# Two attentions and two gated layers on one core: the second attention's transposed outputs take the values' PSUM bank in five steps, and the expert layer's sum stands two positions earlier

## The chip, the cores and the metric

The kernel runs on one core of a Trainium2 chip. The metric is the device time of one execution in microseconds (us), as the median of several runs; the profiled execution is a further run with its own time.

## The reference, cut to what matters

The input is 32 sequences of 256 tokens and 128 features. Four residual layers follow each other: an attention of 16 heads, an expert layer (per sequence the adapter of the expert that reconstructs the input best, on top of a shared matrix), a causal attention with rotary positions, and a gated channel mix.

```python
x = x + attention(layernorm(x))                  # layer 0, 16 heads of 8
x = x + expert(layernorm(x))                     # per sequence: argmin over 8 experts
x = x + causal_attention_with_rope(layernorm(x)) # layer 1, 16 heads of 8
x = x + r * ((relu(xk @ W_k.T) ** 2) @ W_v.T)    # gated mix with the previous token
...
h = relu(x @ Wd1[e] + bd1[e]); recon = h @ Wd2[e] + bd2[e]      # for all 8 experts
idx = argmin(mean((recon - x) ** 2))                             # one expert per sequence
a = relu(x @ Wa_down[idx] + ba_down[idx])
y = x @ W_base + b_base + a @ Wa_up[idx] + ba_up[idx]
```

## The kernel before, in words

The kernel is a software pipeline, written by hand. Its items are the 32 sequences of the first attention and then the 32 of the second, 64 in all. A step g works on several items at once: it computes the probabilities of item g, the score maxima of item g+2, the projections of item g+4 and the output of item g-1; beside these it serves the expert layer for sequences g-2 to g-5 and the gated mix for sequences g-34 to g-36. Steps 32 and later have the causal attention as their item 0 (`S.kind() == 1`). Five of these, steps 32 to 36, still hold the expert layer's end for sequences 27 to 31 (`S.ffn(-5)`).

A step of the second kind has 12 positions. At each, TensorE scores one chunk for the maxima (`score_a`, into the banks a0 and a1; below a0 to a11 by position) and one for the probabilities (`score_b`, b0 to b11); VectorE reduces the one to maxima, ScalarE takes the exponential of the other, and GpSimd masks it. All other work of the step is put at a position by the table `AT`, a number for each name, and each engine issues its instructions in that order and in no other. Within a position the order is that of the engine's `step` function. A wait therefore holds back everything behind it on its engine.

Eight PSUM banks hold everything that TensorE writes: a0, a1, b0, b1 for the scores, o for the attention's outputs, and m0, m1 and mt for all the rest. An instruction that writes a bank waits until its former content is read. In steps 32 to 36 these functions matter:

- `project_v` (L1183, position 4) writes the values of the next item into m0; `move_values` on ScalarE (L687, position 5, behind exponential 5) moves them to SBUF and signals `v_ready`.
- `transpose_out` (L1228, position 6, called TOUT in the table) transposes the outputs of the item before, 512 columns, into the bank that `out_bank` names: mt in steps of the second kind. `divide` on VectorE (L850 and L859, position 7) reads them and signals `normed`.
- `f_project_up` (L1322 and L1324, position 8, F_UP) writes the expert layer's sum into mt, so it waits for `normed`. `f_update` on VectorE (L920, position 9, F_UPDATE) adds it to the residual and signals `f_x_updated`.
- `m_project_kr` (L1354 and L1356, position 9, in steps 35 and on) and `f_hidden_units` (L1274, position 10, in steps up to 34) write mt again, so they wait for `f_x_updated`.
- `m_transpose_x` (L1336, position 8, in steps 34 and on) writes m0; `transpose_x` (L1138, position 0 of the next step) writes m0 too.
- On the SP queue, in this order within a step: the loads of the stacks, `carry_max` (L366, waits for `move_max` on ScalarE, L656, position 8), `load_adapter` (L376 to L379, four loads of one expert's matrices, which wait for `f_project_up` of the sequence before), and the stores of the parts. `f_project_down` (L1311, position 1 of the next step) waits for the four loads.

Of the kernel before, what the change touches and what calls it, by code (L numbers as in the profile page):

```python
# [11 lines left out]
NT = T // P  # L12
# [10 lines left out]
class Batch:  # L23
# [9 lines left out]
    def before(self, k):  # L33
        return Batch(self.b - k) if self.b >= k else None
# [23 lines left out]
class Step:  # L58
# [10 lines left out]

    def table(self):  # L70
        return 2 if self.g > 2 * NB else self.kind()

    def remainder(self):

        return self.item(4) if self.kind() == 0 else self.item(3) if self.g > NB else None
# [42 lines left out]
class Layer:  # L118
# [23 lines left out]
    def probs_at(self, n, c):  # L142
# [14 lines left out]
         STATS=2, F_MOMENTS=3, CENTRE=4, COSINES=6, ROPE_SUM=7, F_EXPERT=6, DIVIDE=8, F_UPDATE=9,  # L157
         F_STATS=10, F_BIAS=12, UPDATE=13, F_CENTRE=14,
         M_MIXED=None, M_GATE=None, M_CENTRE=None, M_STATS=None,
         F_HID=0, MOVE_X=2, OUT=3, F_MOVE_X=4, MOVE_Q=5, MOVE_K=6, SWAP=5, MOVE_MAX=6, ROUND1=7, ROUND2=9, MOVE_BACK=10,  # L160
         F_RELU=13, MOVE_V=14, M_ACT=None, M_SQUARE=None, M_MOVE_X=None,
         SPLIT=0, RSTD=3, BIAS=12, SINES=6, REST1=8, REST2=10, F_RSTD=12, M_RSTD=None, M_DELTA=None),
    dict(TX=0, F_DOWN=1, F_GRAM=1, F_TX=2, M_V=2, LAST_PV=2, QK=3, F_LOSS=3, V=4, TOUT=6, TMAX=7, F_UP=8, M_TX=8,
         TBACK=10, M_KR=9, F_H=10, Y=11, PV_AFTER=3,
         M_STATS=0, STATS=1, F_STATS=1, M_CENTRE=4, F_MOMENTS=2, M_GATE=3, M_MIXED=6, F_EXPERT=4, COSINES=5,
         F_CENTRE=6, DIVIDE=7, ROPE_SUM=8, F_UPDATE=9, CENTRE=9, F_BIAS=11, UPDATE=11,
         M_SQUARE=0, MOVE_X=1, F_HID=2, OUT=3, F_MOVE_X=3, SWAP=4, MOVE_Q=4, MOVE_K=4, MOVE_V=5, MOVE_MAX=8,
         M_MOVE_X=9, ROUND1=9, MOVE_BACK=10, M_ACT=10, ROUND2=11, F_RELU=11,
         REST2=0, M_DELTA=1, F_RSTD=4, SPLIT=3, SINES=5, RSTD=6, M_RSTD=2, REST1=10, BIAS=11),
# [1 line left out]
    dict(dict.fromkeys(("TX", "F_DOWN", "F_GRAM", "F_TX", "LAST_PV", "QK", "F_LOSS", "V", "TOUT", "TMAX", "F_UP",  # L171
                        "TBACK", "F_H", "Y", "STATS", "F_STATS", "F_MOMENTS", "F_EXPERT", "COSINES", "F_CENTRE",
                        "DIVIDE", "ROPE_SUM", "F_UPDATE", "CENTRE", "F_BIAS", "UPDATE", "MOVE_X", "F_HID", "OUT",
# [7 lines left out]
def network(nc, a, out, x_sb, w, mem, column):  # L181
# [4 lines left out]
    NORM, PROJECT, LOAD, SCORE, CARRY, DONE = 5, 4, 3, 2, 1, -1  # L186
# [4 lines left out]
    with ctx:  # L191
# [6 lines left out]
        def bank(nm):  # L198
            return ctx.enter_context(nc.psum_tensor(nm, [P, 512], F32))
# [60 lines left out]
        bank_o, m0, m1, mt = bank("o"), bank("m0"), bank("m1"), bank("mt")  # L260

        layers = []
        for index in range(2):
# [18 lines left out]
        m_v_in_psum, m_gated_ready, m_result_ready, m_stored = map(  # L282
            sem, ("m_v_in_psum", "m_gated_ready", "m_result_ready", "m_stored"))
# [33 lines left out]
            return ps[:, :].rearrange("p (h c) -> p h c", c=2 * HD)  # L317

        def out_bank(S):
            return m0 if S.kind() == 0 else mt  # L320

        def kr_bank(S):
            return bank_a[0] if S.table() == 2 else mt
# [450 lines left out]
        def _(dve):  # L774
# [129 lines left out]
            def f_expert(f):  # L904
                n = f.n % 2
                dve.wait_ge(f_loss_in_psum, f.count())
                nc.vector.tensor_tensor(f_negloss[:, n, :], mt[0:1, 0:E], w["neg_bias_loss"][:, :], ALU.add)\
                    .then_inc(f_loss_moved, 1)
                dve.wait_ge(f_loss_moved, f.count())
                dve.sem_inc(apart, 1)  # L910
                nc.vector.max(f_best8[:, n, :], f_negloss[:, n, :]).then_inc(f_best_found, 1)
                dve.wait_ge(f_best_found, f.count())
                dve.sem_inc(apart, 1)
                nc.vector.max_index(f_best_at[:, n, :], f_best8[:, n, :], f_negloss[:, n, :])\
                    .then_inc(f_expert_known, 1)
# [44 lines left out]
            def step(S):  # L960
                at = AT[S.table()]
                scored, head, done = S.item(SCORE), S.item(PROJECT), S.item(DONE)
                for p in range(positions(S)):
# [16 lines left out]
                    if p == at["F_EXPERT"] and S.ffn(-4):  # L980
                        f_expert(S.ffn(-4))
                    if p == at["F_CENTRE"] and S.ffn(-2):
                        f_centre(S.ffn(-2))
                    if p == at["ROPE_SUM"] and head and head.layer.causal:
                        rope_sum(head)
                    if p == at["DIVIDE"] and done:
                        divide(done, out_bank(S))
# [68 lines left out]
        def _(pe):  # L1056
# [70 lines left out]
            def transpose_x(it, S):  # L1127
                sig = it.layer.sig
                if it.place() == 0:
                    pe.wait_ge(ident_loaded, 16)  # L1130
                pe.wait_ge(sig.xn_done, it.count(NT))

                if S.item(0):
                    pe.wait_ge(S.item(0).layer.sig.v_ready, S.item(0).count(NT))
                if S.mix(-3):
                    pe.wait_ge(m_xnT_ready, S.mix(-3).count())
                for t in range(NT):
                    mm = nc.tensor.transpose(m0[:, t * P:(t + 1) * P], xn[:, it.n % 2, t, :], w["ident"][:, :])  # L1138
                mm.then_inc(sig.xnT_in_psum, 1)
# [70 lines left out]
            def transpose_out(it, S):  # L1210
                sig = it.layer.sig
                pe.wait_ge(sig.out_moved, it.count())
                ps = out_bank(S)
                if S.kind() == 0:

                    pe.wait_ge(S.item(CARRY).layer.sig.maxT_ready, S.item(CARRY).count())
                else:

                    if S.ffn(-4):
                        pe.wait_ge(f_loss_moved, S.ffn(-4).count())  # L1220
                    if S.ffn(-6):
                        pe.wait_ge(f_x_updated, S.ffn(-6).count())
                    if S.mix(-4):
                        pe.wait_ge(m_gated_ready, S.mix(-4).count())
                for t in range(NT):
                    for region in range(2):
                        at = (t * 2 + region) * P
                        mm = nc.tensor.transpose(ps[:, at:at + P], outT[:, region, t * P:(t + 1) * P],  # L1228
                                                 w["ident"][:, :])
                mm.then_inc(sig.out_in_psum, 1)  # L1230
# [83 lines left out]
            def f_project_up(f, S):  # L1314
                pe.wait_ge(f_hid_ready, f.count())

                if S.ffn(-4):
                    pe.wait_ge(f_loss_moved, S.ffn(-4).count())
                if S.kind() == 1:
                    pe.wait_ge(S.item(DONE).layer.sig.normed, S.item(DONE).count())  # L1320
                for t in range(NT):
                    nc.tensor.matmul(mt[:, t * P:(t + 1) * P], f_xnT[:, f.n, t * P:(t + 1) * P],  # L1322
                                     w["w_base"][:, :], start=True, stop=False)
                    mm = nc.tensor.matmul(mt[:, t * P:(t + 1) * P], f_hidT[:, t * P:(t + 1) * P], f_up[:, :],  # L1324
                                          start=False, stop=True)
                mm.then_inc(f_y_in_psum, 1)

            def m_transpose_x(m, S):
                pe.wait_ge(m_xn_done, m.count(NT))

                if S.item(CARRY):
                    pe.wait_ge(S.item(CARRY).layer.sig.v_ready, S.item(CARRY).count(NT))
                if S.mix(-3):
                    pe.wait_ge(m_xnT_ready, S.mix(-3).count())
                for t in range(NT):
                    mm = nc.tensor.transpose(m0[:, t * P:(t + 1) * P], m_xn[:, t, :], w["ident"][:, :])  # L1336
                mm.then_inc(m_xnT_in_psum, 1)

            def m_project_kr(m, S):
                ps = kr_bank(S)  # L1340
                pe.wait_ge(m_mixed_ready, m.count(2))
                if S.table() == 2:

                    pe.wait_ge(layers[1].sig.a_maxed, NB * layers[1].NA)
                    pe.wait_ge(m_tanh_ready, m.before(1).count())
                else:

                    if S.ffn(-5):
                        pe.wait_ge(f_x_updated, S.ffn(-5).count())
                    if S.item(DONE):  # L1350
                        pe.wait_ge(S.item(DONE).layer.sig.normed, S.item(DONE).count())
                    if S.mix(-4):
                        pe.wait_ge(m_gated_ready, S.mix(-4).count())
                nc.tensor.matmul(ps[:, 0:T], w["w_kT"][:, :], m_mixed[:, 1, :], start=True, stop=True)  # L1354
                for t in range(NT):
                    mm = nc.tensor.matmul(ps[:, T + t * P:T + (t + 1) * P], m_mixed[:, 0, t * P:(t + 1) * P],  # L1356
                                          w["w_rT"][:, :], start=True, stop=True)
                mm.then_inc(m_kr_in_psum, 1)
# [12 lines left out]
            def step(S):  # L1371
                at = AT[S.table()]
                it, scored, head, done = S.item(0), S.item(SCORE), S.item(PROJECT), S.item(DONE)
                for p in range(positions(S)):
                    if p == at["TX"] and head:
                        transpose_x(head, S)
# [18 lines left out]
                    if p == at["TOUT"] and done:  # L1395
                        transpose_out(done, S)
# [162 lines left out]
```

## Time and profile before

| what | us |
|---|---|
| median of 3 runs | 1186.44 (1185.82 to 1188.58) |
| the profiled execution | 1181.86 |
| its span, first to last instruction | 1180.2 |
| TensorE busy in it | 1130.0 (96%) |
| VectorE busy | 952.5 (81%) |
| ScalarE busy | 815.2 (69%) |
| GpSimd busy | 588.1 (50%) |

The span leaves 1.7 us of the profiled execution's time outside the first and last instruction. The steps are read from the timeline of TensorE: each step of the second kind begins with `transpose_x` (L1138), and `transpose_out` (L1228) stands at its position 6. Steps 32 to 36 lie between 643 us and 741 us of the span. In a timeline the first number of a row is the start, the second how long the merged instructions were under way; TensorE's instructions overlap, so distances are taken from start to start.

### The profile page before, as it was taken

What the parts mean: (1) busy time and instruction counts of PE and PEld (TensorE: products, weight loads), DVE (VectorE), ACT (ScalarE), POOL (GpSimd) and SP (SyncE); (2) the same over time, 40 slices, a digit from 0 to 9 for tenths busy, and PEclk for the clock granted to TensorE, in tenths of its full rate; (3) what the DMA queues carried; (4) which work ended last, traced back from release to release, by engine and by line L of the source; (5) the groups of instructions that cost most, each with busy time, mean ns of one, the idle gap of its engine ahead of it and who ended that gap; (6) DMA issues with size and microseconds to landing.
All of it is one profiled execution on the core that took longest, in us unless ns stands there. A gap on an engine that the chain in (4) does not pass through costs nothing. (4 is left out here: it accounts for less than half of the span.)

```text
span 1180.2 us, 37303 instructions
## 1 busy us (share of the span) xinstructions
PE 1130.0 (96%) x13132; PEld 809.1 (69%) x13132; DVE 952.5 (81%) x2399; ACT 815.2 (69%) x1793; POOL 588.1 (50%) x1131
## 2 busy tenths in 40 slices
PE   3999999999999999999999998999999999999995
PEld 2466677677777777777666676777777777777664
DVE  4878888888888888888886777889889998888753
ACT  2278767777777777767766666777777777777672
POOL 4433233232333323233232666777777777777662
PEclk9999999999999999999999999999999999999998
DMA  5865443434434343443424234445454555454400
GB/s 148 215 154 143 101 109 87 114 84 104 101 86 117 89 103 94 94 108 83 115 69 115 71 97 94 111 116 122 119 122 117 128 128 124 112 126 118 98 17 18
DMA packets 113707, 126.06 MB, mean 107 GB/s; under 512 B 15697, under 2 KB 103922, under 8 KB 104306
## 3 DMA queue, kind: packets, MB, share of 16 engines
q1 hardware_dynamic: 113090, 123.41, 43.2%
q8 instruction: 105, 1.72, 0.7%
q14 instruction: 80, 0.66, 0.2%
q10 hardware_dynamic: 432, 0.27, 0.1%
HBM read 84.32 MB, written 37.75 MB: 103 GB/s over the span
## 5 line engine op out<-in xcount | busy, mean ns | idle before, releaser
L593 ACT ACTIVATE probs<-b 128x512 f32<-128x512 f32 x896 | 530.0, 597 | 279.3 <-PE b L1097 275.1
L783 DVE TENSOR_REDUCE negmax<-a 128x2 f32<-128x512 f32 (+1 forms) x896 | 600.8, 682 | 126.4 <-PE a L1074 118.3
L1074 PE MATMUL a<-kstack,qstack 72*128 72x256 bf16 (+1 forms) x2048 | 353.5, 265 | 12.9 <-DMA kstack<-parts_scratch 9.3
L1097 PE MATMUL b<-qstack,kstack 75*128 75x256 bf16 (+1 forms) x2048 | 344.4, 259 | 2.2 <-ACT probs L593 1.8
L1074 PEld LDWEIGHTS a<-kstack,qstack 72*128 72x128 bf16 x2048 | 174.2, 99 | 123.2 <-DVE negmax L783 49.2
L1120 PE MATMUL o<-probs,vpad 128*32 128x256 f32 (+1 forms) x4096 | 246.7, 358 | 2.1 <-POOL probs L461 2.1
L461 POOL TENSOR_SCALAR_AFFINE_SELECT probs<-probs 128x256 f32<-128x256 f32 (+1 forms) x384 | 184.4, 489 | 80.9 <-ACT probs L593 77.8
L1097 PEld LDWEIGHTS b<-qstack,kstack 75*128 75x128 bf16 x2048 | 182.2, 97 | 27.4 <-ACT probs L593 5.3
L472 POOL TENSOR_TENSOR resid<-qk,parts 128x512 f32<-128x512 f32 x64 | 76.1, 1189 | 187.8 <-ACT parts L642 187.7
L1120 PEld LDWEIGHTS o<-probs,vpad 128*32 128x32 f32 x4096 | 109.3, 109 | 81.0 <-issue 16.2
L1071 PE MATMUL a<-mask,ident_bf 128*128 128x256 bf16 (+1 forms) x384 | 119.4, 311 | 2.2 <-DMA kstack<-parts_scratch 2.2
L478 POOL TENSOR_TENSOR parts<-resid,parts 128x512 bf16<-128x512 f32 x64 | 74.0, 1156 | 32.4 <-ACT parts L647 32.4
L487 POOL CAST mparts<-negmax 128x32 bf16<-128x32 f32 x64 | 13.4, 209 | 99.1 <-DVE negmax L783 99.1
L1071 PEld LDWEIGHTS a<-mask,ident_bf 128*128 128x128 bf16 x384 | 37.4, 97 | 25.7 <-issue 8.5
L502 POOL TENSOR_SCALAR vareps<-meanvar 128x2 f32<-128x2 f32 x64 | 18.0, 282 | 73.4 <-DVE meanvar L799 73.4
L525 POOL TENSOR_TENSOR roped<-roped,w_late 128x512 f32<-128x512 f32 x32 | 34.8, 1089 | 36.6 <-ACT roped L635 36.6
L506 POOL TENSOR_TENSOR rstd<-vareps,w_first 128x2 f32<-128x2 f32 x64 | 46.0, 720 | 11.7 <-POOL vareps L502 7.5
L868 DVE TENSOR_TENSOR x_sb<-m,x_sb 128x256 f32<-128x256 f32 x64 | 26.9, 420 | 29.5 <-PE m L1250 29.5
L642 ACT ACTIVATE parts<-qk 128x512 bf16<-128x512 f32 x64 | 40.0, 626 | 14.1 <-DVE qk L844 13.8
L647 ACT ACTIVATE parts<-resid 128x512 bf16<-128x512 f32 x64 | 41.1, 642 | 9.0 <-POOL resid L472 9.0
L821 DVE TENSOR_SCALAR xn<-x_sb,meanvar,rstd 128x128 f32<-128x128 f32 x128 | 38.9, 346 | 6.5 <-POOL rstd L506 6.5
L1288 PE MATMUL mt<-f_hx 128*32 128x32 f32 (+1 forms) x2048 | 42.9, 236 | 0.0
(137 smaller groups left out, 1684.5 us busy)
## 6 DMA issues: line engine op xcount, KB each, us to landing
qstack<-parts_scratch SPq DMA_DIRECT2D x192, 192.0 KB
kstack<-parts_scratch SPq DMA_DIRECT2D x192, 192.0 KB
parts_scratch<-parts SPq DMA_DIRECT2D x64, 384.0 KB, 2.6
parts_scratch<-parts SPq DMA_DIRECT2D x64, 128.0 KB, 2.5
out_dram<-x_sb SPq DMA_DIRECT2D x32, 128.0 KB, 7.0
x_sb<-in_x_dram SPq DMA_DIRECT2D x7, 512.0 KB, 4.2
qstack<-maxT SPq DMA_DIRECT2D x64, 24.0 KB
w_late<-in_w_late_dram SPq DMA_DIRECT2D x2, 672.5 KB, 5.7
```

Source lines behind the costliest of these rows:

```text
L461: nc.gpsimd.affine_select(out=tile, in_=tile, compare_op=ALU.is_ge, fill=0.0, base=0, pattern=[[0, n], [1, P]], channel_multiplier=-1)\
L472: nc.gpsimd.tensor_tensor(resid[:, :, :], qk[:, :, :], parts[:, 0::NPART, :], ALU.subtract).then_inc(sig.part_taken, 1)
L478: nc.gpsimd.tensor_tensor(parts[:, 2::NPART, :], resid[:, :, :], parts[:, 1::NPART, :], ALU.subtract).then_inc(sig.parts_ready, 1)
L506: nc.gpsimd.tensor_tensor(inverse[:, n, :], spread[:, n, :], w["neghalf"][:, 0:NT], ALU.pow)\
L593: nc.scalar.activation(probs[:, layer.probs_at(it.n, c), :], bank_b[c % 2][:, :], ACT.Exp)\
L647: nc.scalar.activation(parts[:, 1::NPART, :], resid[:, :, :], ACT.Copy).then_inc(sig.part_rounded, 1)
L783: nc.vector.tensor_reduce(out=negmax[:, it.n % 2, qt, heads[0]:heads[-1] + 1], in_=bank_a[c % 2][:, :].rearrange("p (h k) -> p h k", k=key ...
L1071: nc.tensor.matmul(masked, w["ident_bf"][:, :], w["mask"][:, 0:len(heads), :], start=True, stop=False, skip_group_check=True)
L1074: mm = nc.tensor.matmul(ps[:, i * keys:(i + 1) * keys], qstack[0:KROWS, it.n, h * T + qt * P:h * T + qt * P + P], kstack[0:KROWS, it.n, h ...
L1097: mm = nc.tensor.matmul(bank_b[c % 2][:, i * nq:(i + 1) * nq], kstack[0:KROWS + MROWS, it.n, h * T + kt * P:h * T + kt * P + P], qstack[0: ...
L1120: mm = nc.tensor.matmul(bank_o[32 * j:32 * j + 32, region * T + q0:(region + 1) * T], vpad[:, it.n % 2, kt, h * 32:(h + 1) * 32], probs[:, ...
L1288: mm = nc.tensor.matmul(mt[e * HE:(e + 1) * HE, g * GW + lo:g * GW + lo + width], f_hx[:, n, t, own:own + HE], f_hx[:, n, t, at:at + width ...
```

## The change

In the steps where `shares()` holds (32 to 36), `transpose_out` writes m0, the bank of the values, and waits for `v_ready` in place of the waits that freed mt. The sum `f_project_up` goes from position 8 to position 6, right behind `transpose_out`, and no longer waits for `normed`; `f_update` goes from position 9 to position 7 on VectorE, behind `divide`. `m_transpose_x` in these steps and `transpose_x` in the next one wait for `normed`, since they overwrite m0; `m_project_kr` no longer does.

```diff
+    def shares(self):
+
+        return self.kind() == 1 and self.ffn(-5) is not None
...
-    dict(TX=0, F_DOWN=1, F_GRAM=1, F_TX=2, M_V=2, LAST_PV=2, QK=3, F_LOSS=3, V=4, TOUT=6, TMAX=7, F_UP=8, M_TX=8,
+    dict(TX=0, F_DOWN=1, F_GRAM=1, F_TX=2, M_V=2, LAST_PV=2, QK=3, F_LOSS=3, V=4, TOUT=6, TMAX=7, F_UP=6, M_TX=8,
...
-         F_CENTRE=6, DIVIDE=7, ROPE_SUM=8, F_UPDATE=9, CENTRE=9, F_BIAS=11, UPDATE=11,
+         F_CENTRE=6, DIVIDE=7, ROPE_SUM=8, F_UPDATE=7, CENTRE=9, F_BIAS=11, UPDATE=11,
...
         def out_bank(S):
-            return m0 if S.kind() == 0 else mt
+            return m0 if S.kind() == 0 or S.shares() else mt
...
+                if S.before().shares():
+                    pe.wait_ge(S.item(DONE - 1).layer.sig.normed, S.item(DONE - 1).count())
...
+                elif S.shares():
+
+                    pe.wait_ge(S.item(CARRY).layer.sig.v_ready, S.item(CARRY).count(NT))
...
             def f_project_up(f, S):
...
-                if S.kind() == 1:
-                    pe.wait_ge(S.item(DONE).layer.sig.normed, S.item(DONE).count())
+                if S.mix(-4):
+                    pe.wait_ge(m_gated_ready, S.mix(-4).count())
...
             def m_transpose_x(m, S):
...
+                if S.shares():
+                    pe.wait_ge(S.item(DONE).layer.sig.normed, S.item(DONE).count())
...
-                    if S.item(DONE):
+                    if S.item(DONE) and not S.shares():
                         pe.wait_ge(S.item(DONE).layer.sig.normed, S.item(DONE).count())
```

TensorE, positions 6 to 9 of step 33, before (a0, a1, b0, b1 are the score banks, `outT` the outputs to be transposed, `f_up` the adapter's second matrix):

```order
L1097 MATMUL b0<-qstack,kstack 128x256 x2
L1228 MATMUL mt<-w_first,outT 128x128 x4
L1071 MATMUL a1<-mask,ident_bf 128x2x128
...
L1205 MATMUL m1<-ident_bf,mparts 48x128 x2
...
L1120 MATMUL o<-probs,vpad 32x128 x4
L1322 MATMUL mt<-w_late,f_xnT 128x128
L1324 MATMUL mt<-f_up,f_hidT 128x128
L1322 MATMUL mt<-w_late,f_xnT 128x128
L1324 MATMUL mt<-f_up,f_hidT 128x128
L1071 MATMUL a1<-mask,ident_bf 128x2x128
```

And of the change (the code's lines stand 7 to 12 further down there):

```order
L1104 MATMUL b0<-qstack,kstack 128x256 x2
L1240 MATMUL m0<-w_first,outT 128x128 x4
L1334 MATMUL mt<-w_late,f_xnT 128x128
L1336 MATMUL mt<-f_up,f_hidT 128x128
L1334 MATMUL mt<-w_late,f_xnT 128x128
L1336 MATMUL mt<-f_up,f_hidT 128x128
L1078 MATMUL a1<-mask,ident_bf 128x2x128
...
L1214 MATMUL m1<-ident_bf,mparts 48x128 x2
...
L1127 MATMUL o<-probs,vpad 32x128 x4
L1078 MATMUL a1<-mask,ident_bf 128x2x128
```

The four matmuls of the sum moved ahead of the chunks a7 and a8, the transposed maxima (`mparts`) and one block of the weighing (L1120); the transposes stayed where they were and changed their bank.

VectorE, positions 7 to 9 of step 33, before (`recip` and `weighed` are `divide`, `x_sb<-mt` is `f_update`, `negmax` the maxima of a chunk):

```order
L783 TENSOR_REDUCE negmax<-a1 128x2
L850 RECIPROCAL recip<-mt 128x32
L859 TENSOR_TENSOR weighed<-mt,recip 128x256
L783 TENSOR_REDUCE negmax<-a0 128x2
L844 TENSOR_TENSOR qk<-roped 128x512
L783 TENSOR_REDUCE negmax<-a1 128x2
L821 TENSOR_SCALAR xn<-x_sb,meanvar,rstd 128x128 x2
L920 TENSOR_TENSOR x_sb<-mt,x_sb 128x256
```

And of the change:

```order
L790 TENSOR_REDUCE negmax<-a1 128x2
L857 RECIPROCAL recip<-m0 128x32
L866 TENSOR_TENSOR weighed<-m0,recip 128x256
L927 TENSOR_TENSOR x_sb<-mt,x_sb 128x256
L790 TENSOR_REDUCE negmax<-a0 128x2
L851 TENSOR_TENSOR qk<-roped 128x512
L790 TENSOR_REDUCE negmax<-a1 128x2
L828 TENSOR_SCALAR xn<-x_sb,meanvar,rstd 128x128 x2
```

The update moved ahead of two maxima, the rotary sum and the centring. ScalarE, GpSimd and the SP queue issue the same instructions in the same order as before.

## Rows read from the trace of the kernel before

**Rows 1.** The page's first part: busy time of the engines over the span.

```profile
PE 1130.0 (96%) x13132; PEld 809.1 (69%) x13132; DVE 952.5 (81%) x2399; ACT 815.2 (69%) x1793; POOL 588.1 (50%) x1131
```

**Rows 2.** Waits of PE in 643 to 741 us: releaser, total us, times, longest.

```profile
PE mt L1354 <- issue: 2.9, 2, 1.5
PE mt L1322 <- DVE weighed L859: 2.3, 4, 0.8
PE mt L1274 <- issue: 2.0, 3, 0.7
```

**Rows 3.** Timeline of PE, steps 33, 34 and 36: start, us, what.

```profile
672.04 0.60 PE L1228 MATMUL mt<-w_first,outT 128*128 128x128 f32 x4
...
681.28 0.38 PE L1138 MATMUL m<-w_first,xn 128*128 128x128 f32 x2
...
691.51 0.60 PE L1228 MATMUL mt<-w_first,outT 128*128 128x128 f32 x4
...
700.57 0.38 PE L1138 MATMUL m<-w_first,xn 128*128 128x128 f32 x2
...
722.79 0.65 PE L1311 MATMUL m<-f_xnT,f_down 128*64 128x256 f32 x2
...
730.00 0.60 PE L1228 MATMUL mt<-w_first,outT 128*128 128x128 f32 x4
...
740.63 0.38 PE L1138 MATMUL m<-w_first,xn 128*128 128x128 f32 x2
```

**Rows 4.** Timeline of PE, steps 31 and 37.

```profile
633.09 0.63 PE L1228 MATMUL m<-w_first,outT 128*128 128x128 f32 x4
...
634.10 0.39 PE L1322 MATMUL mt<-w_late,f_xnT 128*128 128x128 f32 x2
...
634.99 0.27 PE L1071 MATMUL a<-mask,ident_bf 128*128 128x256 bf16 x1
...
638.23 1.03 PE L1274 MATMUL mt<-w_late,f_xnT 128*128 128x256 f32 x4
639.09 0.39 PE L1097 MATMUL b<-qstack,kstack 75*128 75x256 bf16 x2
...
748.94 0.60 PE L1228 MATMUL mt<-w_first,outT 128*128 128x128 f32 x4
...
751.69 0.44 PE L1336 MATMUL m<-w_first,m_xn 128*128 128x128 f32 x2
751.97 0.27 PE L1071 MATMUL a<-mask,ident_bf 128*128 128x256 bf16 x1
...
752.52 0.63 PE L1354 MATMUL mt<-m_mixed,w_late 128*128 128x256 f32 x2
...
753.43 0.27 PE L1071 MATMUL a<-mask,ident_bf 128*128 128x256 bf16 x1
...
756.22 0.38 PE L1138 MATMUL m<-w_first,xn 128*128 128x128 f32 x2
```

**Rows 5.** Timeline of ACT, steps 31, 33 and 36.

```profile
632.58 0.36 ACT L656 ACTIVATE maxT<-m 48x256 bf16<-48x256 bf16 x1
...
672.08 0.44 ACT L687 ACTIVATE vpad<-m 128x128 f32<-128x128 f32 x2
...
730.10 0.44 ACT L687 ACTIVATE vpad<-m 128x128 f32<-128x128 f32 x2
```

**Rows 6.** Timeline of DVE, step 33.

```profile
677.84 0.42 DVE L920 TENSOR_TENSOR x_sb<-mt,x_sb 128x256 f32<-128x256 f32 x1
```

**Rows 7.** Timeline of the SP queue, steps 34 and 35.

```profile
694.53 0.86 SPq L366 DMA_DIRECT2D qstack<-maxT  x1
...
699.05 0.31 SPq L379 DMA_DIRECT2D f_up<-in_ba_up_dram  x1
...
713.51 0.86 SPq L366 DMA_DIRECT2D qstack<-maxT  x1
```

**Rows 8.** The page's sixth part, DMA issues: KB each, median us to landing.

```profile
parts_scratch<-parts SPq DMA_DIRECT2D x64, 128.0 KB, 2.5
```

More of the change, by code:

```diff
@@ L71, in table, with before @@
         return 2 if self.g > 2 * NB else self.kind()
+    def before(self):
+        return Step(self.layers, self.g - 1)
+    def shares(self):
+        return self.kind() == 1 and self.ffn(-5) is not None
     def remainder(self):
```

## The prediction

> **What bounds the kernel now.** I read the page's first part first: TensorE is busy 96% of the span, the other engines 81% at most [rows 1]. Time can then come from two places only, TensorE's work or the moments in which it stands still. The change keeps all of its matmuls, so the stalls count. The view of waits, for TensorE alone and for the stretch of steps 32 to 36, names three [rows 2]. The sum (L1322) waited for `normed` (the releaser is L859) in four of the five steps, 2.3 us in total. Two more are marked "issue", because the profile finds no releaser: L1274 in the three steps 32 to 34, 2.0 us, and L1354 in the two steps 35 and 36, 2.9 us. By the code both wait for `f_x_updated`, the end of L920, which in step 33 runs from 677.84 to 678.26 us [rows 6], so this is the chain to look at: transposes into mt, `divide`, the sum into mt, `f_update`, the next writer of mt. One bank serves five users in turn, and TensorE waits twice per step for VectorE. Together that is 2.3 + 2.0 + 2.9 = 7.2 us, the whole of what the change could win.
>
> For the price I compare steps. From TOUT to the next step's first transpose, step 33 takes 681.28 - 672.04 = 9.24 us, step 34 9.06, step 36 10.63 [rows 3]. Step 37 has no sum and no stall; the same stretch takes 756.22 - 748.94 = 7.28 us there [rows 4]. Steps 32 and 35 repeat 33 and 36 within 0.05 us.
>
> **What the change does to these stretches, without new waits.** Nothing is added or dropped: per step 4 transposes, the sum's matmuls and one update change their place or bank, and no DMA is moved in its queue. The five steps' new length follows from step 37 by parts [rows 4]. The sum costs 634.99 - 634.10 = 0.89 us where it does not wait. The mix's transpose costs 751.97 - 751.69 = 0.28, its projection 753.43 - 752.52 = 0.91, and the hidden units (L1274) 639.09 - 638.23 = 0.86.
> - Steps 35 and 36 hold all that step 37 holds, and the sum: 7.28 + 0.89 = 8.17, with 0.02 for refilling behind a wait 8.19. Against 10.63 that is 2.44 less, each.
> - Step 34 has the hidden units in place of the projection: 8.19 - 0.91 + 0.86 = 8.14, against 9.06: 0.92 less.
> - Steps 32 and 33 have no mix transpose either: 8.14 - 0.28 = 7.86, against 9.24: 1.38 less, each.
>
> Sum 2 x 2.44 + 0.92 + 2 x 1.38 = 8.56 us. It is more than the 7.2 of idle time because each stall also costs the pipeline's refilling.
>
> **The new wait at the transposes.** TOUT now waits for `v_ready`. The values' second move ends at 672.08 + 0.44 = 672.52 us in step 33 and at 730.54 in step 36 [rows 5], while TOUT starts at 672.04 and 730.00 [rows 3]. It has to wait. From ScalarE's end to TensorE's start takes 0.15 us: in step 31 the moved maxima end at 632.94 [rows 5] and the transposes that wait for them start at 633.09 [rows 4]. So TOUT comes 672.67 - 672.04 = 0.63 us later in steps 32 to 34 and 730.69 - 730.00 = 0.69 later in steps 35 and 36: 3 x 0.63 + 2 x 0.69 = 3.27 us. Behind it stands the whole TensorE queue. ScalarE cannot be earlier: the move stands behind exponential 5 and the rotary copies, whose start depends on positions 3 to 5, which do not change relative to the step.
>
> **VectorE's order.** `f_update` now stands ahead of the maxima of a8 and runs 0.42 us [rows 6]. The score chunk a10 needs that maximum. In steps 34 to 36 the mix's matmuls stand between and cover it. In steps 32 and 33 nothing does: between 0 and 0.42 us per step; going through VectorE's order from a7 on I get 0.2, so 0.4 in all. The old waiters are covered now: the update ends about 1 us before L1274 or L1354 comes up, `normed` a little over 0.1 us before the mix's transpose does.
>
> **The adapter's loads.** Here something is late next. `carry_max` waits for a ScalarE move behind a8 and b8, and these stand 0.69 + 0.91 = 1.60 us later in step 35 (the new wait, and the sum ahead of them): it is issued at 713.51 + 1.60 = 715.11. The last of the four loads is issued 699.05 - 694.53 = 4.52 us behind it where nothing else holds the queue [rows 7], so at 719.63. `f_project_down` would come at 722.79 [rows 3] less what step 35 has gained, 2.44 - 0.69 = 1.75: at 721.04. That leaves 1.41 us for landing; the three steps before have about 1.1 us more, since the step ahead of them shortens by 0.3 to 0.6 and not by 1.75. The trace shows no landing for these loads. Below: a landing within 1.41 us costs nothing. Above: the nearest row, stores of 128 KB, lands after 2.5 us [rows 8], which makes 1.1 us in step 36 and next to nothing in the others. The loads are 32 KB and less, so I take the lower half of the middle, 0.5. The Trainium skill, page "DMA: Bandwidth & Descriptors", section "Anatomy of one DMA", puts the fixed part of a DMA at about 2.0 us (fitted for those that GpSimd issues; here SP does), and no row here shows it. By that figure, an estimate, the wait would be 0.6 us and the gain 0.1 smaller.
>
> **Sum.** 8.56 - 3.27 - 0.4 - 0.5 = 4.4 us. The profiled execution would take 1181.86 - 4.4 = 1177.5 us. The runs' median lies 4.6 us above the profiled one, so on their scale the forecast is 1186.44 - 4.4 = 1182.0 us. After step 36 nothing gives the gain back: step 37 and those behind it follow TensorE, and each step hands on its whole state shifted.
>
> **The rivals.**
> - *The wait only moves.* If the values came later than I count by 4.4 / 5 = 0.9 us per step, the new wait would eat the gain: 1186.4 us. For it speaks that ScalarE has no pause from exponential 4 to the values. Against it: nothing ahead of them changes, and their end stands 0.48 and 0.54 us behind TOUT's old start in steps 33 and 36.
> - *All stalls go.* If the values' wait were covered, the old idle time would be saved, 7.2 us: 1179.2 us. That would need TensorE to run ahead past a waiting transpose, or ScalarE to take the values first; its order does not change, so little speaks for it.
> - *The adapter's loads become the bound: slower.* They are issued up to 1.7 us later while the step behind needs them earlier. A landing of L us costs L - 1.41 in step 36 and about L - 2.5 in each of steps 33 to 35. The gain without this term, 4.9 us, is eaten from L = 3.45 on. Today the last load of step 35 is issued about 4.5 us behind 713.51, and `f_project_down` at 722.79 shows no wait, so L is under 4.8; at 4.7 the cost is 3.3 + 3 x 2.2 = 9.9, and the kernel would be 5.0 slower: 1191.4 us. Against it stands the 2.5 us of a larger transfer [rows 8].
> - That the change does not do what it says is excluded by the built order: the sum stands right behind the transposes, and its wait for `normed` is gone.
>
> **How the numbers follow.** The forecast (wait of the adapter between 0 and 1.1 us, gain 3.8 to 4.9) gets 0.76, all stalls gone 0.07, the wait that only moves 0.13, the adapter as bound 0.04. A measurement of this kernel can tell about 0.2% from no change, 2.4 us; the forecast's whole range lies beyond that, so faster has 0.76 + 0.07 = 0.83, the same 0.13, slower 0.04. The range reaches from all stalls gone, 1179.2, to the forecast's smallest gain with the scatter of the runs on top (the highest lies 2.1 us above the median): 1186.4 - 3.8 + 2.1 = 1184.7, a little widened towards the rival of no gain, 1185.2.
>
> **What would show it.** In the profile after, steps 32 to 36: the waits at L1322, L1274 and L1354 (there L1334, L1286 and L1368) are gone. TOUT, now into m, starts 0.15 us behind the second values' move, with an idle time of about 0.5 us ahead of it. Step 33 from the old to the new TOUT is shorter by about 0.5 us, steps 35 and 36 by 1.75 each. In step 36 `f_project_down` shows an idle time of 0 to 1.1 us; more than that there, or any in steps 33 to 35, speaks for the loads. If L1286 or L1368 still wait, VectorE is later than counted, and the gain is under 2 us. If TOUT waits 1.5 us, the first rival holds.

## The result and the profile after

| | before | after |
|---|---|---|
| median, us | 1185.82 (9 runs, 1181.38 to 1188.58) | 1179.01 (9 runs, 1175.81 to 1180.72) |
| ratio after to before | | 0.9941, 95% interval 0.9926 to 0.9956 |
| the profiled execution, us | 1181.86 | 1179.01 |
| from the first transpose of step 32 to that of step 37, us | 97.99 | 93.20 |

The kernel became faster by 7.0 us (5.2 to 8.8 by the interval), 0.6%. Forecast were 4.4 us and a time of 1182.0, and the measured time lies 0.2 us below the range. In the profiled executions, though, the five steps became shorter by 4.79 us, close to the forecast. So two things are to be explained: why the steps came out as counted, and where another 2 us came from.

The waits of TensorE in the same stretch, 643 to 741 us, of the profile after ([rows 2] has them for the kernel before):

```profile
PE m L1240 <- ACT vpad L694: 2.5, 5, 0.5
PE m L1323 <- DMA f_up<-in_ba_up_dram: 0.3, 1, 0.3
```

The three waits of [rows 2] are gone. The new one stands ahead of the transposes in all five steps, five times 0.5 us, and one is for the adapter's loads. The timeline of TensorE after, steps 33 to 36, answers to [rows 3]:

```profile
672.32 0.63 PE L1240 MATMUL m<-w_first,outT 128*128 128x128 f32 x4 [0.47 <-ACT vpad L694]
672.78 0.39 PE L1334 MATMUL mt<-w_late,f_xnT 128*128 128x128 f32 x2
...
676.33 0.38 PE L1104 MATMUL b<-qstack,kstack 75*128 75x256 bf16 x2
676.70 0.28 PE L1078 MATMUL a<-mask,ident_bf 128*128 128x256 bf16 x1
...
680.33 0.38 PE L1147 MATMUL m<-w_first,xn 128*128 128x128 f32 x2
...
691.20 0.63 PE L1240 MATMUL m<-w_first,outT 128*128 128x128 f32 x4 [0.47 <-ACT vpad L694]
...
699.33 0.38 PE L1147 MATMUL m<-w_first,xn 128*128 128x128 f32 x2
...
718.06 0.38 PE L1147 MATMUL m<-w_first,xn 128*128 128x128 f32 x2
...
720.06 0.65 PE L1323 MATMUL m<-f_xnT,f_down 128*64 128x256 f32 x2 [0.29 <-DMA f_up<-in_ba_up_dram]
...
727.95 0.63 PE L1240 MATMUL m<-w_first,outT 128*128 128x128 f32 x4 [0.53 <-ACT vpad L694]
...
736.08 0.38 PE L1147 MATMUL m<-w_first,xn 128*128 128x128 f32 x2
```

From TOUT to the next step's first transpose, step 33 now takes 680.33 - 672.32 = 8.01 us (worked out: 7.86 and 0.2), step 34 699.33 - 691.20 = 8.13 (8.14), step 36 736.08 - 727.95 = 8.13 (8.19).

The total times of the two profiled executions differ by 2.85 us only, 1.94 less than the stretch. Of these, 0.24 lie ahead of step 32 and 0.3 in the steps between 741 and 1092 us, where the changed kernel's lead falls from 4.56 to 4.27 us. The other 1.4 lie in the last 88 us, where the granted clock is 0.91 on average before and 0.86 after (from 1100 us on). Over all profiles of the two kernels, the time outside the stretch is 1079.3 to 1088.7 us before (six, mean 1084.0) and 1084.1 to 1085.6 after (three, mean 1085.0), so no change of it stands out from its scatter, and one execution's total is not a measure of the other's.

### The profile page after: what moved, and what is told of

Same layout as the page of the kernel before. It is cut to its first block and busy times, and to the rows that moved or that the text cites. A ratio compares the mean times of both kernels' runs of the same rounds, so it can differ in the third digit from the quotient of the medians.

```text
span 1177.3 us, 37307 instructions
## 1 busy us (share of the span) xinstructions
PE 1130.8 (96%) x13132; PEld 809.7 (69%) x13132; DVE 951.7 (81%) x2399; ACT 815.6 (69%) x1793; POOL 588.3 (50%) x1131
## 5 line engine op out<-in xcount | busy, mean ns | idle before, releaser
L1262 PE MATMUL m<-l_wo_heads,weighedT 128*128 128x128 f32 x256 | 42.8, 290 | 0.5 <-ACT weighedT L681 0.5
```

Of the source, the lines that this page charges most:

```text
L1262: mm = nc.tensor.matmul(m1[:, t * P:(t + 1) * P], weighedT[:, t * P:(t + 1) * P], layer.w["wo_heads"][:, :], start=True, stop=True)
```

## The experiments

The stretch is always read from the first transpose of step 32 to that of step 37. "Fall" means that the granted clock in it is below 1.00 somewhere.

| run | stretch, us | fall | median, us | ratio to before |
|---|---|---|---|---|
| control, before again | 100.99 | step 36 | 1185.63 | 0.9988 (0.9967 to 1.0008) |
| changed kernel again | 93.21 | none | 1179.4 | 0.9944 (0.9921 to 0.9966) |
| sum ahead of the transposes | 90.03 | none | 1176.22 | 0.9918 (0.9888 to 0.9949) |
| update late | 103.09 | step 36 | 1187.11 | 1.0016 (0.9992 to 1.0040) |
| before, waits filled | 98.02 | none | 1181.53 | 0.9968 (0.9949 to 0.9987) |
| sum ahead, loads ahead | 89.42 | none | 1174.64 | 0.9920 (0.9901 to 0.9940) |
| before, third and fourth profile | 100.86, 98.01 | step 36, none | | |
| bank alone | 100.65 | step 35 | 1185.6 | 1.0005 (0.9985 to 1.0025) |
| before, fifth and sixth profile | 100.87, 100.86 | step 36, step 36 | | |
| changed kernel, third profile | 92.91 | none | | |

**The kernel before again, as a control.** No edit.

> The kernel before, unchanged, as a control. The theory that the five steps' 4.8 us (read from step to step in the two profiles) is all of the change's effect expects a ratio of 1.000 within its interval here, and the same stretch from step 32 to step 37 as in the first profile, 98.0 us, whatever the time of the execution; what an execution differs by lies in the granted clock outside that stretch. The theory that the stalls of the old order cost more in most executions than in the profiled one (a fall of the clock in steps 32 to 36) expects a longer stretch, 100 us, and a granted clock below 1.00 in it.

The ratio fits both. The stretch decides: it took 3.0 us more than in the first profile, all of it in step 36. The timeline of TensorE of this execution, steps 35 to 37:

```profile
717.36 0.67 PE L1354 MATMUL mt<-m_mixed,w_late 128*128 128x256 f32 x2 [1.45 <-issue]
...
733.48 0.46 PE L1322 MATMUL mt<-w_late,f_xnT 128*128 128x128 f32 x2 [0.76 <-DVE weighed L859]
...
736.83 1.19 PE L1354 MATMUL mt<-m_mixed,w_late 128*128 128x256 f32 x2 [1.45 <-issue]
737.82 1.06 PE L1356 MATMUL mt<-w_late,m_mixed 128*128 128x128 f32 x4
...
739.31 0.64 PE L1097 MATMUL b<-qstack,kstack 75*128 75x256 bf16 x2
...
743.53 0.38 PE L1138 MATMUL m<-w_first,xn 128*128 128x128 f32 x2
...
744.19 0.38 PE L1097 MATMUL b<-qstack,kstack 75*128 75x256 bf16 x2
```

The waits are the known ones, 0.76 and 1.45 us. Behind the last of them the matmuls take 1.7 to 1.8 times as long: those of L1354 1.19 us where they took 0.67 in step 35, and the two of L1097 0.64 us at 739.31 where they take 0.38 at 744.19. Its view of stretches (duration, busy time of PE, PEld, DVE, ACT and POOL, granted clock, DMA share, GB/s) shows why:

```profile
721.06:736.40 15.34, 13.56 (x146) 9.88 (x144) 12.71 (x32) 9.76 (x21) 10.88 (x22) 1.00 0.52 122
736.40:743.20 6.80, 6.37 (x38) 4.62 (x39) 1.72 (x4) 2.95 (x8) 2.79 (x5) 0.50 0.00 0
743.20:759.12 15.92, 15.92 (x179) 12.12 (x178) 13.81 (x33) 11.05 (x26) 11.70 (x23) 1.00 0.48 118
```

From 736.4 to 743.2 us the granted clock is 0.50, that is 1.2 GHz, the lower of its two levels. It fell at 736.40 us, during the last of four waits of 0.8 to 1.5 us, two in step 35 and two in step 36: that wait ends at 736.83. The same waits in step 35 brought no fall. The first profile of the kernel before has 1.00 in the whole stretch.

**The changed kernel again.** No edit.

> The changed kernel, unchanged, to narrow its ratio. Effect of 4.8 us alone: ratio 0.9959 (4.8 of 1185.6), the stretch from step 32 to step 37 at 93.2 us as in the first profile. Effect of about 7 us: ratio 0.9941 again, with a shorter rest of the kernel in the executions' spans.

Ratio 0.9944, the stretch at 93.21 us, no fall. So both halves of the puzzle repeat: 4.8 us in the steps, 6.6 us (4.0 to 9.4) in the median, though this interval alone would not exclude 4.8.

**The sum ahead of the transposes.**

```diff
+                    if p == at["F_UP"] and S.ffn(-5):
+                        f_project_up(S.ffn(-5), S)
                     if p == at["TOUT"] and done:
                         transpose_out(done, S)
...
-                    if p == at["F_UP"] and S.ffn(-5):
-                        f_project_up(S.ffn(-5), S)
```

> As the changed kernel, but within position 6 the sum is issued ahead of the transposes. The sum needs neither the values nor their bank and takes 0.89 us, the wait for the values 0.63 to 0.69. If the wait at the transposes is a pure wait for the values' move, the sum covers it whole: the idle time ahead of the transposes goes from 2.5 us to 0, and the five steps shorten by another 3.2 us, to 90.0 us from step 32 to step 37. If the transposes would have stood still anyway (VectorE's or ScalarE's pace behind them decides), the idle time moves to a8 to a10 or to the next scores and the stretch stays near 93 us.

The stretch is 90.03 us. TensorE's timeline, step 33 of this run:

```profile
670.98 0.38 PE L1104 MATMUL b<-qstack,kstack 75*128 75x256 bf16 x2
671.20 0.39 PE L1334 MATMUL mt<-w_late,f_xnT 128*128 128x128 f32 x2
...
671.87 0.39 PE L1336 MATMUL mt<-f_up,f_hidT 66*128 66x128 f32 x2
672.09 0.60 PE L1240 MATMUL m<-w_first,outT 128*128 128x128 f32 x4
```

The sum starts without a pause, and the transposes follow it 0.22 us behind the start of its last pair: no idle time is left there (0.4 us for the adapter's loads stay in step 36). The new wait was a pure wait for the values, and 3.2 us of the change's price were avoidable.

**The update back at position 9.**

```diff
-         F_CENTRE=6, DIVIDE=7, ROPE_SUM=8, F_UPDATE=7, CENTRE=9, F_BIAS=11, UPDATE=11,
+         F_CENTRE=6, DIVIDE=7, ROPE_SUM=8, F_UPDATE=9, CENTRE=9, F_BIAS=11, UPDATE=11,
```

> As the changed kernel, but with the update back at VectorE's position 9, behind two maxima, the rotary sum and the centring. By the prediction's chain the update is what L1286 and L1368 wait for: their waits come back with about 1.1 us in each of steps 32 to 34 and 1.6 in each of steps 35 and 36, 6.7 us in all, more than the change gained: the stretch from step 32 to step 37 is about 100 us, 2 us longer than before. If the sum's earlier place on TensorE was what counted, the stretch stays near 93 to 94 us.

The waits of TensorE in the stretch:

```profile
PE mt L1286 <- issue: 3.8, 3, 1.3
PE m L1240 <- ACT vpad L694: 2.5, 5, 0.5
PE mt L1368 <- DVE x_sb L927: 2.0, 1, 2.0
PE mt L1368 <- issue: 2.0, 1, 2.0
```

They are back with 7.8 us (6.7 expected; the terms named there add up to 6.5). In one step the profile names the releaser that it left open before: L927, the update. That the update is what holds them was read from the code alone until here. The stretch is 103.09 us, 3 more than expected; step 36, with a granted clock of 0.92, holds part of it (a fall of 3.4 us at half the clock, so at most 1.7 us), and steps 32 to 35 alone (81.63 us against 78.51) are 3.1 us longer than before.

**The kernel before with its waits filled.** In steps 35 and 36 the matmuls of b8 and b9 are repeated into the same place; the output is the same.

```diff
-                for i, j in enumerate(groups):
+                for i, j in list(enumerate(groups)) * times:
...
-                        score_b(it, p)
+                        late = S.g in (NB + 3, NB + 4)
+                        score_b(it, p, 3 if late and p == 8 else 6 if late and p == 9 else 1)
```

> The kernel before, with TensorE's two waits in steps 35 and 36 filled with work: the score matmuls of b8 are issued three times over and those of b9 six times over into the same bank, the same values, before ScalarE is told. If the clock's fall in step 36 (half the clock for 6.8 us in the control run) comes from TensorE's standing still in steps 35 and 36, it is gone here in every execution: granted clock 1.00 from step 32 to 37, the stretch 98 us as in the undisturbed profile, and the median about 2 us below that of the kernel before (ratio 0.998), although the waits cost the same time. If the fall has another cause and the 7 us are scatter, nothing changes: ratio 1.000, or slower by what the added matmuls delay.

More work made the kernel faster: ratio 0.9968, 3.8 us (1.5 to 6.0). Its waits of TensorE, then steps 35 and 36 in the view of stretches:

```profile
PE mt L1274 <- issue: 2.0, 3, 0.7
PE mt L1322 <- DVE weighed L859: 1.4, 4, 0.4
PE mt L1354 <- issue: 0.7, 2, 0.4
```

```profile
701.10:721.69 20.59, 19.68 (x269) 15.04 (x270) 14.46 (x40) 12.07 (x27) 12.00 (x24) 1.00 0.37 90
721.69:741.17 19.48, 18.75 (x203) 14.39 (x203) 14.43 (x34) 12.18 (x28) 12.65 (x24) 1.00 0.39 96
```

The idle time at L1354 went from 2.9 to 0.7 us, but the steps take 20.59 and 19.48 us, the same as in the first profile: the schedule won nothing. What changed is what TensorE did in its waits. This speaks for the standing still as what the clock falls after. "Every execution" was more than one profile can show, since two of six profiles of the kernel before have no fall either; the timed runs bear it out through the median. Not all of the 3.8 us need come from this stretch: the profiled execution with the waits filled took 1178.70 us, 3.2 less than the first of the kernel before, with the same stretch and no fall in either.

**The loads ahead as well.** On top of the sum ahead of the transposes:

```diff
+                if S.shares() and S.ffn(-4):
+                    load_adapter(S.ffn(-4))
                 if S.item(CARRY):
                     carry_max(S.item(CARRY))
-                if S.ffn(-4):
+                if S.ffn(-4) and not S.shares():
                     load_adapter(S.ffn(-4))
```

> As the run with the sum ahead of the transposes, and in the five steps the SP queue issues the adapter's four loads ahead of the move of the maxima, since the sum now ends before the maxima are there. The wait of f_project_down in step 36, 0.4 us idle and about as much again in refilling and spacing, goes; the move of the maxima is issued about 1.5 us later and is needed only at the next step's b0. Stretch from step 32 to step 37: 89.5 us. If the maxima land too late, the first b of the next steps wait and the stretch is longer than 90.0.

The stretch is 89.42 us, and the profile names no wait for the loads or the maxima in it. On the SP queue of step 35 the last load now precedes the move of the maxima:

```profile
711.53 0.30 SPq L386 DMA_DIRECT2D f_up<-in_ba_up_dram  x1
711.95 0.84 SPq L373 DMA_DIRECT2D qstack<-maxT  x1
```

Its median is the lowest of all. The ratios, 0.9920 here and 0.9918 without this step, do not tell the two apart; the stretches do, by 0.6 us.

**The kernel before, third to sixth profile.** No edit.

> The kernel before, one more profile, to count how often the clock falls in step 36: the first profile has no fall there, the second has one. If falls make up the difference between 4.8 and 7 us, they are in most executions; each costs the stretch 3 us.

> As the run before it: one more profile of the kernel before, for the count.

> The kernel before, profile five: a fall of the clock in step 36 makes the stretch 101 us, none leaves it at 98.0. So far two of four have one.

> The kernel before, profile six, for the same count of falls in step 36: 101 us with one, 98.0 without.

Step 36 in the third and in the fourth profile:

```profile
720.98:743.31 22.33, 20.06 (x186) 14.67 (x185) 14.43 (x34) 12.71 (x28) 13.88 (x26) 0.85 0.35 84
```

```profile
723.59:743.07 19.48, 17.21 (x185) 12.96 (x185) 14.44 (x34) 12.18 (x28) 12.73 (x24) 1.00 0.40 96
```

A fall costs the step 2.85 us. Of the six profiles four have it (the control, the third, fifth and sixth), and the two without have the stretch at 97.99 and 98.01 us. The fall does not decide the execution's total: the fourth took 1188.40 us without one, the sixth 1181.95 with one, and the difference lies outside the stretch.

**The bank alone.** The changed kernel with `F_UP=8` and `F_UPDATE=9`, as before the change.

> The bank alone: the transposed outputs lie in the values' bank in the five steps, but the sum stays at TensorE's position 8 and the update at VectorE's position 9. By the chain, the wait of the sum for normed goes, the wait for the values comes, and the next writer of mt still waits for an update that stands behind two maxima, the rotary sum and the centring: worked out step by step the stretch from step 32 to step 37 is about 98.5 us, no shorter than before (98.0), and the waits at L1286 and L1368 are as long as before or longer. If the bank is what gains, the stretch is 95 us or less.

The waits of TensorE, and the view of the stretch in which L1368 and what follows run in step 35:

```profile
PE m L1240 <- ACT vpad L694: 2.5, 5, 0.5
PE mt L1286 <- issue: 2.0, 3, 0.7
PE mt L1368 <- DVE x_sb L927: 1.5, 1, 1.5
PE mt L1368 <- issue: 1.5, 1, 1.5
```

```profile
721.32:724.73 3.41, 3.41 (x14) 2.82 (x15) 0.69 (x1) 0.38 (x1) 0.89 (x1) 0.50 0.09 19
```

The wait for `normed` is gone, that for the values has come, and the next writers of mt wait as long as before (5.0 us in all, 4.9 in [rows 2]). The ratio is 1.0005. The stretch, 100.65 us, includes a fall, this time in step 35, at the end of such a wait. It lasted 3.4 us at half the clock and so cost at most 1.7: without it the stretch would still be 98.9 us or more, no shorter than before. The bank gains nothing; it only lets the sum and the update move up.

**The changed kernel, third profile.** No edit.

> The changed kernel, profile three: no fall of the clock between step 32 and step 37, and the stretch at 93.2 us, as in the two profiles so far. A fall here would say that the changed kernel's own waits, 0.5 us each, bring it too.

No fall, 92.91 us; here the adapter's wait in step 36 did not show. In none of its three profiles does the clock fall in the stretch.

Taken together, the eight profiles with the long waits at L1354 or L1368 (six of the kernel before, the late update, the bank alone; 1.45 to 2.0 us each) have six falls in the stretch, each of which begins in the last 0.8 us of such a wait or right at its end. The six profiles without these waits, or with them filled, have none.

## Why the prediction was right and where it was wrong

**Right, term by term.** The stalls to be had (8.56 us) and the new wait (0.63 to 0.69 us per step) were sized from starts: the new TOUT to the next step agrees within 0.06 us in steps 33, 34 and 36. The extra wait at a10, taken as 0.2 us per step in steps 32 and 33, is 676.70 - 676.33 = 0.37 against 0.22 from one pair of matmuls to the next elsewhere: 0.15. `f_project_down` came as the transfer that is late next, in step 36 alone. The last of the loads is issued at 718.60 us and `f_project_down` starts 1.46 us later:

```profile
713.87 0.86 SPq L373 DMA_DIRECT2D qstack<-maxT  x1
...
718.60 0.32 SPq L386 DMA_DIRECT2D f_up<-in_ba_up_dram  x1
```

So the landing of the last load, 0.5 KB, takes at most 1.46 us there, less than the 2.5 of the row that I bounded it with. The Trainium skill's 2.0 us ("DMA: Bandwidth & Descriptors", section "Anatomy of one DMA") is too long for this load too; that section is on those that GpSimd issues. The wait shows as 0.29 us of idle time where 0.5 was taken. All of it together: 4.79 us in the stretch, 4.4 forecast.

**Wrong: the step from the profiled execution to the median.** "The runs' median lies 4.6 us above the profiled one, so on their scale the forecast is 1186.44 - 4.4 = 1182.0 us." That carries a gain over unchanged, as if whatever makes the other executions longer had nothing to do with the stalls, and so puts at nothing what the clock costs behind a stall. In part it had to do with them. In four of six profiled executions of the kernel before the granted clock fell to 0.50 in step 36, at a wait that the change removes, and cost 2.85 to 3.0 us; the execution that I had was one of the two without. Counted over the six, that is about 4/6 x 2.9 = 1.9 us on the mean, and 4.8 + 1.9 = 6.7 us, against 7.0 (5.2 to 8.8) and 6.6 (4.0 to 9.4) measured. In the means of the stretch, this is 99.9 us over the six profiles before and 93.1 over the three after, 6.8 less. The falls begin at the waits that the change removes and are gone where the waits are gone or filled; and the run with filled waits, with the same schedule and step lengths, had a median 3.8 us lower. The share of executions with a fall is known from six only: the mean cost of 1.9 us is an estimate, a fall in every execution would make it up to 3.0, and that run's interval, 1.5 to 6.0 us, holds both.

So the miss of 3.0 us is made up of about 1.9 for the falls, 0.4 for the stretch (4.79 against 4.4), and 0.6 because the median of the kernel before, 1186.44 from three runs, is 1185.82 from nine. This last part was chance: had the prediction started from 1185.82, its range would have held the measured time. The falls do not explain why the first profiled execution lay 4.6 us under the median. They give 1.9 us of it, and the rest lies outside the stretch.

For the same reason the range was too narrow below. Its end, 1179.2 us, was all idle time saved, and treated a stall's idle time as the most that it can cost. The prediction's own sum priced the stalls at 8.56 us and not at 7.2, which would have put that end at 1177.9. "After step 36 nothing gives the gain back" held to 0.3 us up to 1092 us. The rival that only moves the wait and the one with the loads as the bound did not come; the one with all stalls gone was reached by reordering two calls, by 90.03 us instead of 93.20, but is not what the changed kernel does.

## What to carry to other kernels

A wait of the engine that is the bound has two prices: its own time, which one profile shows, and the clock behind it, which shows in some executions and not in others. Before a gain read from one profile is carried over to the median, take several profiles and compare the granted clock stage by stage; the total of a single execution does not say whether the clock fell in the stage in question. When a wait has to be added at a place, look for work of the same engine that does not need what is waited for, and issue it first.

## What the runs showed of the hardware

I had not expected that the clock falls at waits this short: none of TensorE's waits in steps 35 and 36 of the kernel before is longer than 1.46 us, and in four of its six profiles the granted clock fell to 0.50 in the second of the two waits at L1354, for 6.8 us each time. With these waits filled down to 0.36 us, its one profile had no fall. That it comes in some executions of one program and not in others, at the same place, is shown; what decides it in an execution is not.

The changed kernel's own waits, 0.5 us each and one per step, went with a granted clock of 1.00 in all three profiles.
